# Graph attention layer: x and adjacency loads among the stores of the setup, mask steps at other tiles, the closing flag summed by TensorE

**Profile.** One profiled execution on the slowest core, in us unless ns is written; L12 is line 12 of the kernel. 1 busy time (PEld: TensorE's weight loads), 2 busy tenths in 40 slices (PEclk: granted clock), 3 DMA queues, 4 the chain that ended last, 5 costly groups with the idle time before them and its releaser, 6 DMA issues. The chain is left out here.

```text
span 5784.8 us, 167373 instructions
## 1 busy us (share of the span) xinstructions
PE 5722.5 (99%) x60322; PEld 2176.9 (38%) x60322; DVE 5626.2 (97%) x8689; ACT 5414.9 (94%) x6408; POOL 5327.2 (92%) x1183
## 2 busy tenths in 40 slices
PE   7999999999999999999999999999999999999998
PEld 6433333333333333333333333333333333333333
DVE  5899999999999999999999999999999999999998
ACT  4799999999999999999999999999999999999998
POOL 4699999999999999999999999999999999999997
PEclk9999999999999999999999999999999999999999
DMA  5322222222222222222222222222222222222221
GB/s 175 90 72 80 78 79 78 77 78 79 85 71 79 79 76 85 73 84 78 72 85 77 79 78 77 78 79 78 77 86 71 77 85 72 84 78 72 85 76 59
DMA packets 337353, 465.72 MB, mean 81 GB/s; under 512 B 30849, under 2 KB 204033, under 8 KB 337153
## 3 DMA queue, kind: packets, MB, share of 16 engines
q1 hardware_dynamic: 337152, 463.03, 27.1%
HBM read 436.22 MB, written 26.74 MB: 80 GB/s over the span
## 5 line engine op out<-in xcount | busy, mean ns | idle before, releaser
L896 DVE SCALAR_TENSOR_TENSOR ps<-bank,table,work 128x512 f32<-128x512 f32 x8192 | 5501.2, 743 | 51.7 <-PE bank L1147 15.2
L607 ACT ACTIVATE ps<-ps,shift 128x1024 f32<-128x1024 f32 x4096 | 4426.7, 1144 | 245.7 <-DVE ps L896 245.4
L483 POOL TENSOR_TENSOR work<-ps 128x2048 f32<-128x2048 f32 (+1 forms) x512 | 2356.7, 4603 | 299.0 <-ACT ps L607 271.6
L1164 PE MATMUL bank<-ps,table 128*32 128x512 f32 x16384 | 2172.8, 595 | 0.0
L1147 PE MATMUL bank<-drow,sel 128*32 128x512 bf16 x24580 | 1993.7, 380 | 10.4 <-DVE ps L896 7.2
L435 POOL TENSOR_SCALAR pen<-raw 128x2048 bf16<-128x2048 f32 x257 | 1820.6, 7084 | 25.2 <-issue 3.6
L1147 PEld LDWEIGHTS bank<-drow,sel 128*32 128x32 bf16 x24580 | 691.5, 97 | 1961.0 <-DVE ps L896 1204.1
L1169 PE MATMUL bank<-ps,unit_col 128*8 128x512 f32 x8320 | 1144.5, 592 | 0.2 <-PEq L1301 0.2
L439 POOL TENSOR_TENSOR raw<-raw,pen 128x2048 f32<-128x2048 f32 x257 | 1060.4, 4126 | 0.0
L1153 PE MATMUL bank<-drow,sel 128*128 128x512 bf16 x2047 | 788.4, 385 | 1.8 <-ACT work L600 1.7
L1164 PEld LDWEIGHTS bank<-ps,table 128*32 128x32 f32 x16384 | 474.3, 109 | 411.1 <-issue 173.0
(11 more groups left out here) (120 smaller groups left out, 591.0 us busy)
## 6 DMA issues: line engine op xcount, KB each, us to landing
raw<-in_adj_dram SPq DMA_DIRECT2D x257, 1024.0 KB, 5.3
table<-table_dram SPq DMA_DIRECT2D x512, 272.0 KB
ps<-in_x_dram SPq DMA_DIRECT2D x8, 1024.0 KB, 12.2
table_dram<-resid SPq DMA_DIRECT2D x64, 128.0 KB, 1.7
resid_dram<-result SPq DMA_DIRECT2D x64, 128.0 KB, 1.8
sel<-col_dram SPq DMA_DIRECT2D x512, 12.0 KB
resid<-resid_dram SPq DMA_DIRECT2D x16, 512.0 KB, 5.4
out_dram<-result SPq DMA_DIRECT2D x16, 512.0 KB, 4.3
```

Source lines behind the costliest of these rows:

```text
L483: gp.tensor_tensor(dsum[:, s % 2, lo - 4:hi - 4, :], ps[:, lo:hi, 2 * v, :], ps[:, lo:hi, 2 * v + 1, :], ALU.add).then_inc(paired, 2)
L607: nc.scalar.activation(two, two, ACT.Exp, bias=shift[:, h:h + 1], scale=scales[h]).then_inc(p_ready, 1)
L896: v.scalar_tensor_tensor(ps[:, PLACE[h], 2 * v_half + at % 2, :], V[at % 4][:, :], table[:, at // 2, at % 2, C + h:C + h + 1], tbl[:, at % ...
L1164: return mm(NUM[m // G][g:g + D, :], table[:, at, j, h * D:(h + 1) * D], ps[:, m, 2 * v + j, :], start=fresh, stop=False, skip_group_check ...
```

**Timings so far.**

| what | value |
|---|---|
| time, median of 3 | 5786.08 us (5786.01 to 5787.0) |
| the profiled execution | 5786.59 us, span 5784.8 us |
| TensorE / VectorE / ScalarE / GpSimd busy | 99% / 97% / 94% / 92% |
| TensorE busy in 220 to 240 us | 20.00 of 20.00 us |
| TensorE busy in 0 to 20, 20 to 40, 80 to 100, 180 to 200 us | 5.39, 12.94, 15.44, 14.45 us |
| granted clock there | 1.00, 0.90, 0.83, 0.57 |
| line 780 starts on tiles 56 to 58 | 161.76, 163.76, 165.76 us |
| line 780 starts on tiles 34 and 39 | 112.72 and 126.70 us |
| GpSimd's second penalty step | starts at 111.32 us, takes 7.08 us |
| x loads | 8 of 1024 KB, issued from 4.23 us on |
| last output store | issued at 5776.21 us; such a store lands after 4.3 us (median) |

**Reference program.**

```python
h = jnp.maximum(_layernorm(x, axis=-1), 0.0)           # x: 8192 x 256
hh = (h @ W.T).reshape(n, 8, 32)                       # 8 heads of 32
s_src = jnp.einsum('nhd,hd->nh', hh, a_src)
s_dst = jnp.einsum('nhd,hd->nh', hh, a_dst)
attn = s_src[:, None, :] + s_dst[None, :, :]
attn = attn + adj[:, :, None] * We[:, 0] + be          # adj: 8192 x 8192
attn = jnp.where((adj > 0)[:, :, None], attn, -jnp.inf)
attn = softmax(leaky_relu(attn, 0.2), axis=1)
out = x + einsum('ijh,jhd->ihd', attn, hh).reshape(n, 256) + h @ Wr.T + br
```

**Patch.** SyncE issues the first four parts of x ahead of the stores and the other five, with the two adjacency loads, after the stores of chosen tiles; x's first 8 tiles are split into parts of 2 and 6. VectorE and ScalarE normalise the first part ahead of the small work on W and We. GpSimd's penalty and mask steps of the setup move from tiles 24, 30, 36, 42 to 25, 41, 56, 62. In each closing of a block GpSimd adds the residual before it checks the range of the sums. The last flag is summed over partitions by a matmul with a column of ones.

```diff
+        XT = T // XL
+        XPARTS = [(0, 2), (2, T // XL)] + [(g * T // XL, (g + 1) * T // XL) for g in range(1, XL)]
@@ SyncE
-            for g in range(XL):
-                n = T // XL
-                sp.dma_start(xs[:, g * n:(g + 1) * n, :], ...).then_inc(x_here[g], 16)
+            for n in range(4):
+                load_x(n)
...
-            for s in range(2):
-                load_raw(0, s, s, s)
             for t in range(T):
                 store_tile(t)
+                if t % XT == 2 and t // XT + 4 < len(XPARTS):
+                    load_x(t // XT + 4)
+                if t in (XT + 6, 2 * XT + 6):
+                    load_raw(0, t // XT - 1, t // XT - 1, t // XT - 1)
@@ GpSimd
-                if t == 24:
+                if t == 25:
                     penalise(0, 0)
-                elif t == 30:
+                elif t == 41:
                     mask(0, 0)
-                elif t == 36:
+                elif t == 56:
                     penalise(4, 1)
-                elif t == 42:
+                elif t == 62:
                     mask(4, 1)
...
             def finish(n, here, seen):
                 gp.wait_ge(turn_read, n * 5 + 6)
+                gp.wait_ge(here, seen)
+                gp.tensor_tensor(result[:, :, :], result[:, :, :], resid[:, :, :], ALU.add).then_inc(result_ready, 1)
...
-                gp.wait_ge(here, seen)
-                gp.tensor_tensor(result[:, :, :], result[:, :, :], resid[:, :, :], ALU.add).then_inc(result_ready, 1)
...
-            gp.wait_ge(again_ready, 1)
-            gp.partition_all_reduce(again_all[:, :], again[:, :], P, RMAX).then_inc(again_spread, 1)
@@ ScalarE
+            act.wait_ge(unit_zero, 1)
+            nc.scalar.activation(warm[:, :], unit_col[:, 0:1], ACT.Sqrt)
+            root(0)
+            normal(0)
+            normal(1)
             act.wait_ge(wT_done, 1)
...
-            root(0)
-            for t in range(3):
-                normal(t)
             flipped(0)
+            root(1)
+            normal(2)
@@ VectorE
             ins.then_inc(amat_ready, 1)
+            variance(0)
+            norm(0)
...
-            variance(0)
-            norm(0)
             variance(1)
+            norm(1)
+            variance(2)
             for t in range(T):
                 rest(t)
-                if t % XT == 2 and t // XT + 1 < XL:
-                    norm(t // XT + 1)
-                if t % XT == 4 and t // XT + 2 < XL:
-                    variance(t // XT + 2)
+                if t % XT == 2 and t // XT + 2 < len(XPARTS):
+                    norm(t // XT + 2)
+                if t % XT == 4 and t // XT + 3 < len(XPARTS):
+                    variance(t // XT + 3)
...
-                    dve.wait_ge(result_ready, ib + 1)
+                    dve.wait_ge(range_step, ib * 5 + 1)
...
-            v.tensor_copy(again_flag[:, :], again_all[:, :]).then_inc(flag_ready, 1)
+            v.tensor_scalar(again_flag[0:1, :], V[0][0:1, 0:1], 0.5, None, ALU.is_gt).then_inc(flag_ready, 1)
@@ TensorE
+            pe.wait_ge(again_ready, 1)
+            mm(V[0][0:H, 0:1], unit_col[:, H - 1:], again[:, :], start=True, stop=True).then_inc(again_spread, 1)
```

More of the change, by code:

```diff
@@ L76, in gat_layer @@
         again = sb("again", [P, 1])
-        again_all = sb("again_all", [P, 1])
         again_flag = sb("again_flag", [P, 1], I32)
@@ L175, in gat_layer @@
         small_here = sem("small_here")
-        x_here = [sem(f"x_here{g}") for g in range(XL)]
+        x_here = [sem(f"x_here{g}") for g in range(len(XPARTS))]
         amat_ready = sem("amat_ready")
@@ L256, in gat_layer, with part_of @@
         edge_free = sem("edge_free")
+        def part_of(t):
+            return [lo <= t < hi for lo, hi in XPARTS].index(True)
         def over_blocks(eng, block):
@@ L275, in _, with load_x @@
             sp.dma_start(wsb[:, 1], Wr.rearrange("(o p) k -> p o k", p=P)).then_inc(w_here, 16)
+            def load_x(n):
+                lo, hi = XPARTS[n]
+                sp.dma_start(xs[:, lo:hi, :], x[lo * P:hi * P, :].rearrange("(t p) c -> p t c", p=P))\
+                  .then_inc(x_here[n], 16)
             sp.dma_start(acol[:, :, 0], a_dst.rearrange("(o g) d -> (g d) o", o=CK),
@@ L282, in _ @@
             sp.dma_start(br_all[:, :], br.partition_broadcast(P)).then_inc(small_here, 16)
-            for g in range(XL):
-                n = T // XL
-                sp.dma_start(xs[:, g * n:(g + 1) * n, :],
-                             x[g * n * P:(g + 1) * n * P, :].rearrange("(t p) c -> p t c", p=P)).then_inc(x_here[g], 16)
+            for n in range(4):
+                load_x(n)
             def load_raw(ib, jq, g, s):
@@ L442, in with_residual @@
                 k = t % 4
-                if t % (T // XL) == 0:
-                    gp.wait_ge(x_here[t // (T // XL)], 16)
+                if t in [lo for lo, hi in XPARTS]:
+                    gp.wait_ge(x_here[part_of(t)], 16)
                 if t >= 4:
@@ L534, in _ @@
         def _(act):
[L535 to L540, removed]
+            act.wait_ge(unit_zero, 1)
+            nc.scalar.activation(warm[:, :], unit_col[:, 0:1], ACT.Sqrt)
             def root(g):
-                at = slice(g * (T // XL), (g + 1) * (T // XL))
+                at = slice(*XPARTS[g])
                 act.wait_ge(var_ready, g + 1)
@@ L547, in normal @@
             def normal(t):
-                if t % (T // XL) == 0:
-                    act.wait_ge(norm_ready, t // (T // XL) + 1)
+                if t in [lo for lo, hi in XPARTS]:
+                    act.wait_ge(norm_ready, part_of(t) + 1)
                 if t >= 4:
@@ L568, in _ @@
             root(0)
-            for t in range(3):
-                normal(t)
+            normal(0)
+            normal(1)
+            act.wait_ge(wT_done, 1)
+            for k in range(CK):
+                nc.scalar.activation(wall[:, k, 0:C], flip[0][:, k * C:(k + 1) * C], ACT.Copy)
+                nc.scalar.activation(wall[:, k, C + 2 * H:], flip[1][:, k * C:(k + 1) * C], ACT.Copy)
+                nc.scalar.activation(wall[:, k, C:C + 2 * H], projA[0][:, k * 2 * H:(k + 1) * 2 * H],
+                                     ACT.Copy).then_inc(wT_kept, 1)
             flipped(0)
+            root(1)
+            normal(2)
             def fill_sel(k):
@@ L579, in _ @@
             for t in range(T):
-                if t % (T // XL) == 1 and t // (T // XL) + 1 < XL:
-                    root(t // (T // XL) + 1)
+                if t % XT == 1 and t // XT + 2 < len(XPARTS):
+                    root(t // XT + 2)
                 if t + 1 < T:
@@ L721, in _, with variance, norm @@
             ins.then_inc(amat_ready, 1)
+            def variance(g):
+                lo, hi = XPARTS[g]
+                dve.wait_ge(x_here[g], 16)
+                for t in range(lo, hi):
+                    v.bn_stats(stats[:, t, :], xs[:, t, :]).then_inc(stat_done, 1)
+                for t in range(lo, hi):
+                    dve.wait_ge(stat_done, t + 1)
+                    v.bn_aggr(mv[:, t, :], stats[:, t, :]).then_inc(aggr_done, 1)
+                dve.wait_ge(aggr_done, hi)
+                at = slice(lo, hi)
+                v.tensor_scalar(nmr[:, at], mv[:, at, 1], EPS, None, ALU.add).then_inc(var_ready, 1)
+            def norm(g):
+                at = slice(*XPARTS[g])
+                dve.wait_ge(sqrt_done, g + 1)
+                v.reciprocal(rstd[:, at], rstd[:, at]).then_inc(rstd_done, 1)
+                dve.wait_ge(rstd_done, g + 1)
+                v.scalar_tensor_tensor(nmr[:, at], mv[:, at, 0], -1.0, rstd[:, at], ALU.mult, ALU.mult)\
+                 .then_inc(norm_ready, 1)
+            variance(0)
+            norm(0)
             v.tensor_scalar(w_neg[:, :], w_all[:, :], 0.0, None, ALU.is_lt)
@@ L750, in _ @@
             dve.wait_ge(wsgn_step, 5)
[L752 to L772, removed]
             def rest(t):
@@ L990, in _ @@
                 turned_sums(NIB - 1, step)
-            dve.wait_ge(result_ready, NIB + 1)
+            dve.wait_ge(range_step, NIB * 5 + 1)
             v.tensor_reduce(worst[:, :], fine[:, :], AX.X, ALU.min).then_inc(fine_step, 1)
```

**Outcome.** The edit hardly moved the run time (-0.46%).

The changed kernel takes 5759.98 us (median; 5758.87 to 5760.53) where the kernel before took 5786.05 us in the same series: 26.07 us less, ratio 0.9954 with a 95% interval of 0.9944 to 0.9964. The profiled execution took 5759.52 us, its span 5757.7 us. The prediction was 5761 us.

A forecast was written before the change was run, and what follows sets the result against it. TensorE-bound score loop (some 5,590 us) unchanged; setup 11 + 10 + 2 = 23 us less about 1.5 for loads among stores, plus about 3.5 at the end: 25 us in all, 5761 us, between 5755 and 5768.

The forecast's parts named there:

- The stores behind the loads: Setup projection: all x and two adjacency loads queued ahead of the first store delay tiles; about 11 us should go.
- The mask steps: Setup: GpSimd's mask steps overlap VectorE stretches at two places; starting them at the new tiles should save about 10 us.
- The early start: Start of the setup: two tiles of x and an early square root bring the projection forward by perhaps 2 us.
- The loads among the stores: Setup: loads that now run among the stores take back about 1.5 us of the gain.
- The fear that every scattered load holds the stores past their four buffers: Setup: five x and two adjacency loads cost some 3 us each, 21 us back, about 5782 us; same 0.05.
- The closing: End: with a matmul under 1 us, the last store decides, landing some 4.3 us after issue; about 3.5 us go.

**Why the prediction was right, and which term was not.**

The kernel went from 5786.05 to 5759.98 us because the tile projection of the setup lost its stalls, the wait behind x's loads above all, and started earlier (20.9 us together by the traces), and because the closing flag left GpSimd and the last store was issued earlier (5.7 us). All that lies between differs by 0.6 us in the two profiled executions, less than the six executions of the changed kernel differ among themselves (5758.87 to 5760.53 us).

**The stores behind the loads: right.** The step was that the first stores stood behind all loads in SyncE's one queue, and that about 11 us would go. Tiles 2 to 8 took 23.32 us before and 12.59 us after, 10.73 us less. With all loads put back ahead of the stores and nothing else, tile 4 waited 11.79 us for its buffer and the kernel took 5771.51 us, 11.5 us more. This is the largest part of the outcome. The forecast counted, beside the wait, that the next four tiles took 10.39 us and not 8.0; they now take 8.59 us. Behind the wait TensorE had run partly at its lower level (a mean granted clock of 0.81 from 23 to 50.5 us), and it now has 1.00 there; with the loads put back it had 0.71 again from 42.5 to 52.5 us, and the four tiles took 10.29 us. So the stall cost more than its own length.

**The mask steps: right, a little too large.** The step was that GpSimd's 7.1 us penalty step holds a VectorE operation, and that other tiles would save about 10 us. Tiles 20 to 24 went from 15.55 to 9.08 us and tiles 34 to 39 from 13.98 to 11.23 us, 9.2 us together. The forecast took 2.00 us per tile for the undisturbed pace, 8.0 and 10.0 us; VectorE's statistics and splitting stay in these tiles, and the changed kernel takes 9.08 and 11.23 us. With the steps at the old tiles the kernel took 5768.06 us, 8.1 us more; with the one held operation taken off VectorE as well, tiles 20 to 24 took 9.17 us again although the penalty step lay there, and the kernel took 5763.36 us. So at tiles 20 to 24 it is the held operation, and what VectorE has queued behind it, and not GpSimd's own lateness; for tiles 34 to 39 the held operations are read from the trace and were not taken away. The operation reads and writes 128x8 f32 elements in SBUF, takes 0.17 us alone, and ended within 0.03 us of the penalty step when they met. Its 4.94 us in the kernel before are 4.77 of the 6.47 us that tiles 20 to 24 lost there; the rest goes with a mean granted clock of 0.78 from 76.5 to 92 us, where the changed kernel has 1.00. The statistics beside it took 2.70 us for eight, during the step as well as without it.

The Trainium skill, "SBUF — State Buffer", section "Who interferes with whom", states that an operation of VectorE in a mode that uses two ports, which `tensor_scalar` can enter, contends with GpSimd for a shared pair of ports: whichever issues first has the pair for its whole instruction, and the other blocks fully. By the same section of the Trainium skill an operation of VectorE with two SBUF inputs contends with a GpSimd instruction that reads SBUF, and other operations with at most one SBUF input do not. The traces agree on which operations are hit: the addition of epsilon, a `tensor_scalar`, took 4.89 us instead of 0.17, the normalisation with two SBUF inputs 2.55 us instead of at most 0.69, and the statistics no longer than without it. In the length they differ: the first ended with the penalty step, but the normalisation ended at 99.06 us, 2.57 us before the penalty step did (101.63 us, in the run with the epsilon on ScalarE).

**The early start: right as a sum.** About 2 us were expected; tile 2 came 1.83 us earlier, at 25.02 us. In three runs that start with the same program it came at 25.31, 25.78 and 26.02 us, so between 0.8 and 1.8 us were gained, by one profile of the kernel before. With x's first part whole (and 4 MB of x ahead of the stores instead of 3), tile 2 came at 28.46 us, later than the 26.85 us of the kernel before, and the kernel took 5762.35 us, 2.4 us more. The part of two tiles earns 2.4 to 3.4 us at tile 2, and the earlier order without it would cost 1.6.

**The loads among the stores: right in kind, smaller than assumed.** 1.5 us were set aside; tiles 24 to 34 took 0.89 us longer, with a wait of 1.90 us for a store at tile 27. It is absent where no loads are scattered (20.84 us for these tiles), but also where they are and the held operation delays tiles 20 to 24 (20.84 us with the steps at the old tiles): it takes scattered loads and tiles that come early. The fear that every scattered load holds the stores past their four buffers, 21 us in all, did not come true: with seven scattered loads VectorE waited for a store at tiles 27 and 28 alone, 2.3 us in all, and ScalarE once, 2.71 us.

**The closing: the mis-sized term.** The step was that after the flag's move the last store decides, that it lands 4.3 us after its issue, and that 3.5 us go, not 5.5. The store does decide: with the residual added last again the flag came 1.6 us before the store was even issued, and the kernel took 5762.04 us, 2.1 us more. But the closing became 5.65 us shorter. The 3.5 us do not follow from the sum's own figures: a store issued 1.3 us earlier, at 5774.9 us, that lands 4.3 us later does so 5.6 us before the end of the span (5784.8 us) and 3.9 us before the flag is written (5783.1 us). The 1.7 us that the kernel before spent behind the flag were left out. The landing was mis-sized too: 4.3 us are the median of all sixteen stores of the output. The last one landed after 3.0 us by the list of the DMA issues of the end alone, and the span ends 4.2 us after its issue, with everything that still follows. In seven of the eight kernels profiled the last store landed after 2.9 or 3.0 us; in the run with the residual added last it took 4.0 us, for which no cause is known.

The 5.65 us need both changes. With the reduction put back on GpSimd the kernel took 5765.97 us, 6.0 us more, and the closing 11.8 us, only 0.5 less than before. With the flag on TensorE and the residual added last the closing took 8.9 us, 3.3 less.

The result of 26.07 us lies near the 25 us forecast. The setup gave 20.9 us where 21.5 were forecast, the closing 5.7 where 3.5 were: the errors have opposite signs, so a small part of the nearness is luck.

**What to carry to other kernels.**

On one queue that is issued in order, a load that isn't needed yet can delay the stores behind it: put in front only what the first stage needs (here 3 MB), and the rest between stores that have slack. A long GpSimd instruction is placed by what VectorE does during it; one tiny SBUF operation that is held stops all that VectorE has queued, so move the step to tiles where VectorE has no such operation (here the reads of PSUM and the statistics were not held), or take the small operation to ScalarE. For the last transfer of a kernel look up that transfer itself (here 3.0 us) and not the median of the profile (4.3), and count what follows it on either path.

**What was not expected of the hardware.**

GpSimd's reduction over partitions shows as 0.38 us of busy time, but at the end idle time that nothing explains stands ahead of it: it began 5.54 us after the instruction that forms its input in the run that put it back (5758.03 and 5763.57 us). In the kernel before it was 6.14 us (5776.43 and 5782.57 us). From the start of that instruction to the start of the one that writes the flag it was 5.95 and 6.55 us, where the matmul with a column of ones took 0.44 us. Whether the other such reduction, in the setup, takes as long isn't shown: VectorE first uses its result 6 us after it shows (164.70 and 158.72 us), but takes three steps of the scores in between.

GpSimd's first construction of the identity matrix waited 7.50 us in the kernel before and 7.69 us in the run with the reduction at the end, and 0.35 us in the six others, which have no such reduction at the end. In both, GpSimd first used x later still (12.11 and 11.41 us); the cause of the wait, and what it costs, were not tried.
